# GpSimd takes the first batch's power ahead of the mix weights, and waits for the router's gates before the fourth expert's subtraction

**Profile.** How to read it: one execution, slowest core, us unless ns; L and a number is a source line. 1 busy time by engine, 2 the same in 40 slices (tenths; PEclk the granted TensorE clock), 3 DMA queues, 4 the chain that set the end, 5 groups by cost and what they waited for, 6 DMA issues and landing times.

```text
span 71.4 us, 1232 instructions
## 1 busy us (share of the span) xinstructions
PE 66.7 (93%) x354; PEld 51.7 (72%) x354; DVE 53.7 (75%) x164; ACT 51.0 (71%) x107; POOL 38.9 (54%) x47
## 2 busy tenths in 40 slices
PE   5979999999789999999999999999999999999960
PEld 2156437999369998876777888888888887889950
DVE  2379399789998877999883998999894396605580
ACT  3447457999972399999999899988788878430000
POOL 5433733693943499991719996029939115680000
PEclk9999999999999999999999999999999999999999
DMA  0864799999950000000005897000000000000013
GB/s 2 259 191 130 191 338 313 319 333 335 335 170 19 0 0 0 0 0 0 0 9 180 315 261 258 22 0 0 5 0 0 0 0 0 0 9 5 0 39 108
DMA packets 9267, 7.41 MB, mean 104 GB/s; under 512 B 728, under 2 KB 7340, under 8 KB 9260
## 3 DMA queue, kind: packets, MB, share of 16 engines
q1 hardware_dynamic: 8444, 6.93, 31.9%
q10 hardware_dynamic: 816, 0.39, 1.9%
HBM read 7.04 MB, written 0.28 MB: 102 GB/s over the span
## 4 chain that ended last, share of the span: by engine, by line
PE 74%; ACT 9%; SPq 5%; POOL 3%; DMA 2%; issue 2%; DVE 1%; DVEq 0%
PE bank L1058 18%; PE bank L1059 18%; PE bank L1062 18%; PE bank L1101 5%; PE bank L968 4%; PE bank L1013 2%; DMA mixw<-in_L_ffn_mix_w_dram 2%; PE bank L1045 2%; POOL rstd L341 2%; PE bank L1051 2%; ACT L494 2%; PE bank L1046 2%; SPq L290 1%; ACT pT L457 1%; SPq L285 1%
## 5 line engine op out<-in xcount | busy, mean ns | idle before, releaser
L819 DVE TENSOR_TENSOR hidl<-bank,hidh 128x512 fp32r<-128x512 f32 x28 | 19.0, 686 | 5.4 <-ACT hidh L530 5.2
L523 ACT ACTIVATE bank<-bank,const_cols 128x512 f32<-128x512 f32 x28 | 18.6, 684 | 3.2 <-PE bank L1062 2.0
L530 ACT CAST hidh<-bank 128x512 fp32r<-128x512 f32 x27 | 16.2, 615 | 0.1
L365 POOL TENSOR_TENSOR w1l<-w1s,w1h 128x512 fp32r<-128x512 f32 x8 | 10.5, 1311 | 7.0 <-DVE w1h L619 4.9
L426 POOL TENSOR_TENSOR pT<-pT 128x512 f32<-128x512 f32 x5 | 6.5, 1305 | 9.6 <-DVE pT L830 9.4
L1058 PE MATMUL bank<-hidh,w2h 128*128 128x512 f32 x28 | 11.2, 399 | 0.1
L1059 PE MATMUL bank<-hidh,w2l 128*128 128x512 f32 x28 | 11.1, 396 | 0.0
L1062 PE MATMUL bank<-hidl,w2h 128*128 128x512 f32 x28 | 11.1, 396 | 0.0
L1058 PE MATMUL bank<-n2h,w1h 128*128 128x512 f32 x27 | 10.7, 395 | 0.0
L1059 PE MATMUL bank<-n2h,w1l 128*128 128x512 f32 x27 | 10.7, 395 | 0.0
L1062 PE MATMUL bank<-n2l,w1h 128*128 128x512 f32 x27 | 10.6, 392 | 0.0
(11 more groups left out here) (132 smaller groups left out, 124.7 us busy)
## 6 DMA issues: line engine op xcount, KB each, us to landing
w1s<-in_L_ffn_w_dram SPq DMA_DIRECT2D x8, 256.0 KB, 5.3
w2s<-in_L_ffn_w_dram SPq DMA_DIRECT2D x8, 256.0 KB, 5.5
weight_all<-weight_rows SPq DMA_DIRECT2D x7, 256.0 KB, 6.1
kv<-in_ctx_dram ACTq DMA_DIRECT2D x1, 256.0 KB, 2.9
xs<-in_x_dram SPq DMA_DIRECT2D x2, 128.0 KB, 3.1
kv<-in_ctx_dram SPq DMA_DIRECT2D x1, 256.0 KB, 3.6
out_dram<-result SPq DMA_DIRECT2D x2, 64.0 KB, 1.6
out_dram<-result ACTq DMA_DIRECT2D x2, 64.0 KB, 1.6
```

What stands on the lines that cost most here:

```text
L365: nc.gpsimd.tensor_tensor(w1l[:, e], w1s[:, e], w1h[:, e].bitcast(F32), ALU.subtract).then_inc(w1l_ready, 1)
L523: nc.scalar.activation(activated(n), chunk_ps(n)[:], ACT.Silu, bias=const_cols[:, n:n + 1]).then_inc(hid_ready, 1)
L530: nc.scalar.copy(hidh[:, n % H_BUFS], activated(n)).then_inc(hidh_ready, 1)
L819: nc.vector.tensor_tensor(hidl[:, n % H_BUFS], activated(n), hidh[:, n % H_BUFS].bitcast(F32), ALU.subtract).then_inc(hidl_ready, 1)
```

**Starting point.**

| | us |
|---|---|
| median of 3 runs | 73.37 (73.31 to 73.42) |
| the profiled execution's own time | 73.27 |
| its span in the profile | 71.4 |
| TensorE busy (matmuls) | 66.7 (93% of the span) |
| VectorE busy | 53.7 (75%) |
| ScalarE busy | 51.0 (71%) |
| GpSimd busy | 38.9 (54%) |

**Task.**

```python
q = layernorm(x)                                  # (x - m) / sqrt(v + eps)
scale = q[:, ::64]                                # one scale for each context column, from every 64th token
p = softmax((q @ ctx.T) * scale)
x = x + p @ ctx
n = layer_norm(layernorm(x), g1, be1)
x2 = layernorm(x) + n + (n @ mix_w + mix_b)
n2 = layer_norm(x2, g2, be2)
probs = softmax(n2 @ router_w)                    # 8 experts
topw, topi = top_k(probs, 2)
h = silu(n2 @ w1[e] + b1[e]);  y = h @ w2[e] + b2[e]
out = x + x2 + sum over the chosen e of topw * y  # schematic
```

**Modification.** GpSimd makes the first batch's power (`x_rstd(0)`) ahead of `mix_and_one()`, which waits for the DMA of the mix weights; the second batch's stays behind it. GpSimd waits for a new semaphore, `gate_ready`, before `first_low(3)`, the subtraction for the fourth expert's first weights. The gate product signals that semaphore in place of VectorE's step counter, and `route_weights` on VectorE waits for it. TensorE makes one more warming product, of 256 columns, behind the six at its start.

```diff
--- before.py
+++ after.py
@@ -250,6 +250,7 @@
         w1l_ready, w2l_ready = sem("w1l_ready"), sem("w2l_ready")
         resid_ready, below_ready, silu_ready, weight_ready, weightT_tp, weightT_ready = (
             sem(n) for n in ("resid_ready", "below_ready", "silu_ready", "weight_ready", "weightT_tp", "weightT_ready"))
+        gate_ready = sem("gate_ready")
         weights_out, spread_in, resid_b2_ready = (
             sem("weights_out"), [sem(f"spread_in{e}") for e in range(E - 1)], sem("resid_b2_ready"))
         hid_mm, hid_ready, first_hidh_ready, hidh_ready, hidl_ready, hid_used, y_part_ready, acc_ready = (
@@ -383,9 +384,9 @@
                 nc.gpsimd.tensor_tensor(resid[:, i], x1s[:, i], x2[:, i], ALU.add).then_inc(resid_ready, 1)
 
             scale_key(0, 2)
+            x_rstd(0)
             mix_and_one()
             x_rstd(1)
-            x_rstd(0)
             first_low(0)
             first_low(1)
             rstd1_of(1)
@@ -403,6 +404,8 @@
             second_low(0)
             second_low(1)
             second_low(2)
+
+            pool.wait_ge(gate_ready, 1)
             first_low(3)
             shifted(2)
             shifted(0)
@@ -784,7 +787,7 @@
 
             def route_gates():
                 wait_step("above_rec")
-                named("gate", nc.vector.tensor_tensor(gate[:], silu_below[:], above_rec[:], ALU.mult))
+                nc.vector.tensor_tensor(gate[:], silu_below[:], above_rec[:], ALU.mult).then_inc(gate_ready, 1)
 
             def route_match():
                 wait_step("wanted")
@@ -793,6 +796,7 @@
 
             def route_weights():
                 settle()
+                dve.wait_ge(gate_ready, 1)
                 step(nc.vector.tensor_reduce(gate_sum[:], gate[:], AX_X, ALU.add))
                 step(nc.vector.scalar_tensor_tensor(out=picked[:], in0=below_rest[:, :, 0:E], scalar=0.0, in1=gate[:],
                                                     op0=ALU.is_equal, op1=ALU.mult))
@@ -968,6 +972,7 @@
                 return nc.tensor.transpose(dst[:, n * P:(n + 1) * P], src, ident[:])
 
             keep_warm(WARM_START, bank[5])
+            keep_warm(1, bank[5], 2 * P)
             pe.wait_ge(ident_ready, 1)
 
             def turn_scale():
```

**Outcome.** Faster: a run takes 0.89% less time than it did.

| | before | after |
|---|---|---|
| median | 73.35 us (73.11 to 74.6, 11 runs) | 72.72 us (72.47 to 73.03, 11 runs) |
| ratio | | 0.9911 (95%: 0.9888 to 0.9935) |
| the profiled execution's own time | 73.27 us | 72.87 us |
| its span in the profile | 71.4 us | 71.1 us |

The change makes the kernel about 0.65 us faster (0.0089 of 73.4 us; 0.5 to 0.8 us by the interval).

A forecast was written before the change was run, and what follows sets the result against it. One chain of TensorE, ScalarE and VectorE up to the first expert, then nearly gapless TensorE from about 26 us, was taken to bound the kernel. 73.37 - 0.3 - 0.25 gave 72.8 us, range 72.4 to 73.2.

The forecast's parts named there:

- second term: Gate product, second move: GpSimd held until the gates are made; VectorE gains up to 0.9 us, 0.25 us counted.
- TensorE's chain sets the end: First scores to first expert: engines take turns in one chain; from about 26 us TensorE, nearly gapless, sets the end.
- The power ahead of the mix weights: First stage, first move: VectorE's first row maximum could start some 0.5 us earlier; 0.3 us counted.
- ScalarE's own queue takes over: Before ScalarE's first exponential: only 0.36 us idle, so not all arrives; TensorE's transposes of the probabilities follow behind score products.
- The late start of the subtraction: GpSimd's subtraction comes some 0.5 us later, but its product is wanted only at the fourth expert, some 5 us on.
- The warming product is free: Start of TensorE: the one more warming product falls into an idle stretch; no time counted.
- The way to the other side: Early power stalls query and key work at 5 us, late subtraction pushes GpSimd's chain: 73.6 us; slower given 0.05.

**Why the prediction was right, and where its sizes were off.**

The forecast was 72.8 us (72.4 to 73.2) and a gain of 0.55 us; measured were 72.72 us and about 0.65 us (ratio 0.9911, interval 0.9888 to 0.9935). The sum came so close although its second term was little more than half of what the timelines show, 0.25 us for 0.43. By the timelines the two moves gave 0.28 and 0.43 us, 0.71 together, which lies within the 0.5 to 0.8 us of the times.

The main cause of the gain is the gate product. In the kernel before, this small product of 128x32 took 1.17 us, because a GpSimd subtraction of 1.30 us ran beside it, and ended with it. With GpSimd held until the gates are made it takes 0.19 us, the low parts that VectorE subtracts for TensorE's next products come sooner, and TensorE's gap ahead of the second expert's first projection closes. With this wait alone, and the power where it was, the ratio was 0.9926 (0.9891 to 0.9961), and the stretch from the first attended tile on VectorE (the end of attention for the first tile, near 13 us) to TensorE's last group of products (near 67 us) was 0.43 us shorter. That the overlap is the cause, and not the later place of the subtraction, was shown by cutting the subtraction in two, with no wait and no other move: the gate product then ended with the first half, after 0.62 us, and the ratio was 0.9912.

Point by point:

- *TensorE's chain sets the end, so that gains of both stages add up.* Right, by the timelines. In three kernels whose gate product still took its full time, a first attended tile earlier by 0.28 us (twice) or later by 1.19 us moved the last products by nearly as much: 0.26 and 0.21 us earlier, 1.19 us later. In the three with the shorter gate product another 0.42 to 0.43 us was gained behind the first attended tile. The times alone leave it open, since the split subtraction without the early power had a ratio of 0.9912 and the whole change 0.9911.
- *The power ahead of the mix weights lets the first row maximum start 0.5 us earlier, of which 0.3 us arrives.* The mechanism holds, and the size as far as it can be told. With this move alone the row maximum stood 0.44 us earlier and the first attended tile 0.28 us, in an execution whose tokens landed 0.13 us later. That the 0.28 us met the forecast's 0.3 so closely is in part luck. The timed ratio, 0.9972 (0.9917 to 1.0026), can't show so little by itself. With the DMA of the mix weights issued later, the kernel took 1.1% more than before in the old order (ratio 1.0114) and no more than before with the power ahead (0.9967, 0.9932 to 1.0002): the old order waits for that landing, the new one doesn't.
- *ScalarE's own queue takes over, and the transposes follow behind the scores.* Right. With the power moved alone, ScalarE began its first exponential at 9.07 us in place of 9.45, with no idle time before it, and TensorE its transposes at 10.10 us in place of 10.32, straight behind the scores.
- *The late start of the subtraction costs nothing.* Right: it began 0.5 us later, and no wait for it appears in the second stage.
- *The freed gate product gives 0.25 us.* This is the term that was mis-sized: 0.43 us. The gap of TensorE ahead of the second expert's first projection was read as about 0.3 us and counted as 0.25, with part of it perhaps kept by ScalarE. Nothing was to be cut, and two small losses were missing. Laid beside the whole change, the kernel before lost 0.31 us ahead of that product (it began at 32.53 us against 32.29, although the stage stood 0.07 us earlier), about 0.08 us on it, as the first product after the gap took 0.47 us and not 0.39, and about 0.05 us at 35.5 us, where another product waited for a low part. ScalarE kept nothing back: it stayed 0.07 us late in the whole change while TensorE came to be 0.36 us ahead.
- *The warming product is free.* As far as can be seen: without it the kernel took 72.74 us (ratio 0.9883, 0.983 to 0.9935), the same within an interval of a few tenths of a microsecond. With it TensorE's next product began at 3.88 us, against 3.87 before.
- *The way to the other side: the early power stalls the query and key work.* It didn't come. Beside the early power (5.19 to 6.05 us in the kernel with this move alone) VectorE's statistics (two together), its query and its key took 0.48, 0.27 and 0.29 us, as before. What did hold a query was GpSimd's sum of the mix weights, in the kernel before (0.49 us) and in the whole change (0.54 us) alike.

The profiled executions of before and after, taken alone, would mislead: in them the first stage gains nothing (13.34 us against 13.27), since in the one of after the tokens happened to land 0.23 us later. That also brought the sum of the mix weights beside the third query, which TensorE turns ahead of its first scores, and no longer beside the fourth; the scores began 0.45 us later (7.50 us against 7.05). In the kernel with the gates' wait alone, where the mix weights happened to land late, the row maximum stood 0.43 us later than before. The order of before carries each such delay of the mix weights to the end.

**What to carry to other kernels.**

Look for a small VectorE instruction whose duration is several times that of its like and which ends with a GpSimd instruction beside it; order the two, or cut the long one into pieces, and count what the engine that sets the end loses at its next wait on VectorE. In a list of in-order work, put nothing that a critical engine needs behind a wait for a DMA that it doesn't need. And size moves of a few tenths of a microsecond by marks in several timelines, since the landing of the first DMAs shifts two executions against each other by as much.

**What the runs showed of the hardware.**

The gate product, with both operands in SBUF, was held for about 1 us by a GpSimd subtraction, while the low parts on VectorE, with one operand in PSUM, took 0.67 to 0.69 us with or without GpSimd at work. The Trainium skill (GPSIMD Engine Reference, section 8, Key points) says that GpSimd shares its SBUF interfaces with VectorE, with contention for VectorE instructions in a 2-port perf mode or with two SBUF inputs. The traces agree for the gate product: 1.17 us beside the subtraction, 0.19 us without it. The hold lasted until the one GpSimd instruction beside it ended, and no longer: with the subtraction split in two, the gate product ended with the first half, after 0.62 us, while the second half was still to run.

Not every overlap costs. Beside GpSimd's powers of 128x2 elements, which last 0.7 to 0.9 us, no VectorE instruction was held measurably: a query beside one took 0.27 us. The sum of two 128x128 tiles, 0.46 to 0.57 us, made a query last 0.48 to 0.54 us in place of 0.28, and each time the query ended 0.07 to 0.08 us behind the sum. What of an instruction, its size or its kind, decides that was not tried.
